# Attention on one core: the order of value products and transposes on TensorE

**Trace summary.** How to read it: one execution, slowest core, us unless ns; L and a number is a source line. 1 busy time by engine, 2 the same in 40 slices (tenths; PEclk the granted TensorE clock), 3 DMA queues, 4 the chain that set the end, 5 groups by cost and what they waited for, 6 DMA issues and landing times. The chain is left out here.

```text
span 4366.6 us, 90061 instructions
## 1 busy us (share of the span) xinstructions
PE 4098.0 (94%) x35860; PEld 3240.5 (74%) x35860; DVE 2886.7 (66%) x3738; ACT 2287.8 (52%) x3306; POOL 2287.6 (52%) x990
## 2 busy tenths in 40 slices
PE   3997899999999999999999985999999999999977
PEld 2775677777777777777777764888888888888853
DVE  3664788888888888888888864344443434554436
ACT  1121688888888788887888842333222311221113
POOL 0100888898998888888988922222222111112105
PEclk7998999999999999999999997999999999999978
DMA  3778999999999899998998855000001300210032
GB/s 119 287 277 279 336 340 324 345 331 335 345 327 332 316 329 345 321 332 322 339 333 316 298 172 173 20 20 20 20 20 39 104 20 20 77 46 30 20 110 78
DMA packets 315886, 896.82 MB, mean 205 GB/s; under 512 B 41540, under 2 KB 140868, under 8 KB 246020
## 3 DMA queue, kind: packets, MB, share of 16 engines
q1 hardware_dynamic: 293476, 833.17, 54.6%
q0 software_dynamic: 11808, 43.91, 2.8%
q10 hardware_dynamic: 10368, 16.79, 1.1%
HBM read 776.31 MB, written 109.05 MB: 203 GB/s over the span
## 5 line engine op out<-in xcount | busy, mean ns | idle before, releaser
L671 POOL TENSOR_TENSOR scores<-scores,mask 128x2048 f32<-128x2048 f32 x448 | 1827.9, 4122 | 291.9 <-DMA scores<-in_fside_Bx16xSxS 291.6
L772 DVE CUSTOM_DVE_ANT_0 scores<-ps_s,scores 128x2048 f32<-128x2048 f32 x512 | 1173.4, 2292 | 272.2 <-PE ps_s L686 142.6
L696 PE MATMUL ps_t<-ident,scores 128*128 128x128 f32 x8192 | 1118.5, 280 | 3.1 <-DVE probsT L779 1.7
L696 PEld LDWEIGHTS ps_t<-ident,scores 128*128 128x128 f32 x8192 | 886.0, 141 | 242.7 <-DVE probsT L779 128.4
L798 ACT ACTIVATE scores<-scores,neg_top 128x2048 f32<-128x2048 f32 x512 | 1026.4, 2005 | 42.6 <-DVE neg_top L772 33.1
L779 DVE COPY probsT<-ps_t 128x512 f32<-128x512 f32 x1024 | 694.0, 688 | 9.5 <-PE ps_t L696 8.4
L686 PE MATMUL ps_s<-keys,queries 128*128 128x512 f32 x2048 | 651.4, 436 | 47.9 <-DMA keys<-scratch_k 21.5
L1250 ACT ACTIVATE act_out<-up,b 128x512 f32<-128x512 f32 x256 | 176.2, 688 | 988.8 <-PE up L127 988.6
L805 ACT ACTIVATE probsT<-ps_t 128x512 f32<-128x512 f32 x1024 | 551.6, 589 | 60.2 <-PE ps_t L696 52.2
L730 PE MATMUL ps_pv<-probsT,values 128*32 128x128 f32 x16384 | 556.0, 276 | 0.9 <-DVE probsT L779 0.9
L730 PEld LDWEIGHTS ps_pv<-probsT,values 128*32 128x32 f32 x16384 | 418.6, 109 | 87.0 <-issue 86.4
(11 more groups left out here) (316 smaller groups left out, 5166.9 us busy)
## 6 DMA issues: line engine op xcount, KB each, us to landing
scores<-in_fside_Bx16xSxS SPq DMA_DIRECT2D x512, 1024.0 KB, 7.5
mask<-scratch_mask SPq DMA_DIRECT2D x128, 512.0 KB, 8.8
queries<-scratch_q SPq DMA_DIRECT2D x512, 64.0 KB, 4.0
keys<-scratch_k SPq DMA_DIRECT2D x128, 256.0 KB, 7.6
mask_rows<-in_mask_Bx1xSxS_bk POOLq DMA_DIRECT2D x8, 2048.0 KB, 10.6
scratch_mask<-mask_rows POOLq DMA_DIRECT2D x32, 512.0 KB, 5.9
x_ffn<-scratch_x SPq DMA_DIRECT2D x16, 1024.0 KB, 5.6
scratch_x<-x_ffn SPq DMA_DIRECT2D x16, 1024.0 KB, 4.3
```

The costliest lines, as they stand in the source:

```text
L671: pool.tensor_tensor(scores[:, n % SLOTS], scores[:, n % SLOTS], mask[:, it % 2], ALU.add).then_inc(masked.sem, 1)
L696: last = pe.transpose(ps_t[:, bank, i * P:(i + 1) * P], scores[:, slot, kt * P:(kt + 1) * P], ident[:])
L772: dve.tensor_tensor_reduce(out=part, in0=ps_s[:], in1=part, scale=-1.0, scalar=-LOW, op0=ALU.add, op1=ALU.min, accum_out=neg_top[:, n % HG ...
```

**Starting point.**

| what | value |
|---|---|
| median of 3 runs | 4367.52 us (4364.67 to 4371.28) |
| the profiled execution | 4368.14 us, span 4366.6 us |
| busy share: PE, DVE, ACT, POOL | 94%, 66%, 52%, 52% |
| VectorE score passes (L772) starting in 1200 to 2200 us | 246, median 2292 ns |
| transfers in 1200 to 2200 us | 328.96 MB, mean 329 GB/s |
| ScalarE exponential (L798), mean of one | 2005 ns |
| ScalarE copy of a quarter (L805), mean of one | 589 ns |
| VectorE copy of a quarter (L779), mean of one | 688 ns |
| in the step of rows 1: last four transposes (weight loads) start, and what they follow | 1510.32 us, value products of 1509.31 us |

**Task.**

```python
scores = jnp.einsum('bhqd,bhkd->bhqk', q / math.sqrt(HEAD_DIM), k)
scores = scores + attention_bias                  # (2, 16, 2048, 2048) f32, read once
scores = jnp.where(src_mask, -jnp.inf, scores.astype(jnp.float32))
probs = jax.nn.softmax(scores, axis=-1).astype(v.dtype)
ctx = jnp.einsum('bhqk,bhkd->bhqd', probs, v)
```

**Modification.** The value products of a step now come directly behind its score products; all four quarters of the head before last are turned after them, in one function.

```diff
-                def turn_most(n, slot):
+                def turn_all(n, slot):
                     before = exists(n - 1, n_heads)
                     pe.wait_ge(exp_done.sem, exp_done.at(n))
                     if before:
...
                         pe.wait_ge(moved_act.sem, moved_act.at(2 * (n - 1) + 1))
                     turn(n, slot, 1, 1)
                     turn(n, slot, 2, 2)
-
-                def turn_last(n, slot):
                     pe.wait_ge(moved_act.sem, moved_act.at(2 * n))
                     turn(n, slot, 3, 0)
...
                     if exists(p, n_heads):
                         qk(p, s, gp, new_group, pair, body)
-                    if exists(p - 2, n_heads):
-                        turn_most(p - 2, (s - 2) % SLOTS)
                     pv(p, s, gp, new_group, pair)
                     if exists(p - 2, n_heads):
-                        turn_last(p - 2, (s - 2) % SLOTS)
+                        turn_all(p - 2, (s - 2) % SLOTS)
```

**Outcome.** The edit cost 0.77% of the run time.

The changed kernel takes 4400.18 us, median of 4 runs (4393.28 to 4406.03), against 4366.1 us (4364.26 to 4371.28) of the kernel before. The ratio is 1.0077, with a 95% interval of 1.0061 to 1.0093. The profiled executions have spans of 4396.8 and 4366.6 us, 30.2 us apart; from the first score pass of the attention to the last it is 2121.7 against 2091.2 us, so all of the difference lies in that stage.

What follows compares the result with a forecast made beforehand. A loop of score pass and score products (3.69 us) would bound plain steps at 3.70 to 3.80 us, with transfers close (3.90 us a head). Taking 0.13 us a head, 67 us, gave 4300 us, range 4270 to 4345.

Steps and rivals of the forecast that it cites:

- nothing is added: In the attention step: moving the value products removes one switch between kinds of matmul and adds no work.
- value products cover the 0.30 us: On TensorE before the twelve transposes: 1.01 us of value products fill the 0.30 us spent waiting for VectorE's copies.
- the loop of score pass and score products: What is left to pace a plain attention step: score pass, score products, score pass, 3.69 us, some 0.2 under 3.91.
- one run of sixteen transposes saves a switch: On TensorE in each step: one switch between kinds of matmul goes, with gaps of 0.17 to 0.20 us.
- the fourth quarter's wait: TensorE's last four transposes, now right behind the third quarter, need ScalarE's copy of the first quarter; a tenth of a us allowed.
- The strongest way to slower: Fourth quarter waits for ScalarE's copy behind a 2.0 us exponential; 0.3 us more a step gives about 4400 us; slower 0.07.
- The extra time of the masked step: The step in eight with the mask product keeps its extra of about 1.2 us.
- The limit of the transfers: Attention stage: 1.337 MB a head at 343 GB/s, estimated floor 3.90 us a head, at most about 85 us gain.

**Why the prediction was wrong.**

I forecast 4300 us, faster by 67, in a range of 4270 to 4345; it became 4400.18, slower by 34. Of the 100 us between the two, 67 are the forecast gain, which did not come (the step that failed in the sum, below); most of the other 34 is the following.

**Main cause of the slowdown: branches that used to be hidden.** TensorE's loop ends a body every eight heads. In the changed order the branch stands behind sixteen transposes, and ahead of the last four the instruction stream itself waits for ScalarE's copy of quarter 0, which comes at the last moment. The branch starts 0.10 us behind that release; itself and the register instructions behind it take 0.56 us until the next score products start. So there is hardly any queued work left to cover it: 0.30 us are lost at each of 52 near body ends (48 where the loop goes back, four where it is left), and each of the two far ones stands 2.3 us longer (6.81 instead of 4.49 us for one of them; there the branch itself is longer too, 6.42 us against 4.68). Before, the value products lay between that copy and the last transposes, and the wait for it was over long before. With the very same order of matmuls and the loop body cut behind the value products, the kernel took 4378.97 us, 21 less (25 by the ratios to the kernel before, 1.0077 and 1.0019). The prediction said that nothing is added and did not look at where the loop ends; this was the step that was missing altogether. Even with the branches hidden again the change would not have been faster: that kernel takes 1.0019 of the one before, 8 us more. The Trainium skill, "Runtime: NRT & Kernel Launch", section "Instruction fetch mechanics", says that a taken branch whose target lies outside the instruction memory's current window has to wait until the target has been fetched. The traces agree: within each far branch one packet of 16 KB lands on a queue of kind "instruction", and the branch ends 1.5 to 1.6 us behind it. While the near loops run, that queue is silent for long stretches (1300 to 1490 us in the changed kernel), so at nearly all near branches no such packet comes.

**The step that failed in the sum: "value products cover the 0.30 us".** The sum took the idle time of the weight loads ahead of the transposes (0.30 us, ended by VectorE) as time of TensorE, so that only the loop of score pass and score products (3.69 us) would be left. But the matmuls of the score products run on for 1.17 us from their start, and in the kernel before the first transposing matmul already started 1.03 us behind them. With VectorE's copy halved in the kernel before, the weight load came 0.25 us sooner, the first transposing matmul only 0.02 us, and the step fell from 3.91 to 3.83 us only (4336.36 us in all). So 0.08 us were to be had, not 0.30. TensorE's own work without the waits takes 3.83 to 3.84 us in either order, more than the 3.69 us of that loop, so the loop did not set the pace of a plain step. And the value products start 1.13 us behind the score products, 0.08 more than the transposes did, with no wait that the trace shows.

**Right: one run of sixteen transposes saves a switch.** I had put 0.17 to 0.20 us on it. Without any wait the sixteen take 1.70 us, against 1.46 + 0.39 = 1.85: 0.15 us saved.

**Right in size, but then no longer covered by a gain: ScalarE's copy.** I had allowed a tenth of a microsecond for the fourth quarter's wait. It is 0.09 us in each step: with that copy cut to 128 of 512 columns the changed kernel took 4342.39 us, and the same cut in the kernel before did nothing (ratio 0.9996). The plain step is thus 0.08 (later value products) - 0.15 (one run) + 0.09 (the copy) = 0.02 us longer: 3.93 instead of 3.91. The change swapped a 0.08 us wait for VectorE for a 0.09 us wait for ScalarE. With those two waits cut short, both orders take the same: 1.13 + 1.01 + 1.70 = 3.84 us in the new one, 0.80 + 1.63 + 1.01 + 0.39 = 3.83 in the old.

**The strongest way to slower named the right wait and the right time, 4400 us, by the wrong sum.** I had the fourth quarter's wait stall every step by 0.3 us more than I thought. It stalls a step by 0.09 us, and holds up the branch besides. That the time came out at 4400 is luck: 0.3 us more in each of 512 steps on top of 4300 us would be 4454. The extra time of the masked step was off too, 0.86 us before and 0.92 after instead of 1.2, but the sum did not use it.

**The limit of the transfers was not what stopped it.** In the changed kernel the transfer engines are busy 0.89 to 0.96 of the middle of the stage, taken in stretches of 200 us, so they still had something left. When both the copy's wait and the open branches were removed (4341.57 us), TensorE's stretches were as short as hoped, but TensorE's matmuls now stood 9.0 us for ScalarE (its weight loads 16.3), which waited for late stores of the context. So at about 30 us under the kernel before, transfers may well be the next limit, as the estimate of 3.90 us a head said; seven steps of 3.83 us and a masked one of 4.77 make 3.95 a head. That they are is not shown.

**What to carry to other kernels.**

Idle time of TensorE's weight loads isn't idle time of TensorE: here 0.30 us of it were worth 0.08. The matmul rows, whose ends are modelled, err the other way: they show hardly any idle time ahead of the transposes (3.1 us in all before, 0.8 after), though the waits cost 0.08 and 0.09 us in each of some 500 steps. So look at both, and take the price of a wait from a run in which its releaser is cut short. Before moving work in a loop body, look at what stands between the last wait of the instruction stream and the branch back; if it is little, the branch comes into the open, and the loop can be cut elsewhere without changing the order of the work.

**What I had not expected of the hardware.**

A far branch is not one fixed cost. In the changed kernel its own record is 6.42 and 6.51 us long, in the kernel before 4.68 and 4.89, and with the loop body cut behind the value products, the order of the work being the same, 4.20 and 3.95:

```profile
L751 PEldq COMPARE_BRANCH  x3: 76/3952/4197, 1484.2 to 2533.5; - x3
```

The lost cover explains only a part of the 2.3 us, then; most of it is that the branch itself is longer. The traces show where: the instruction packet inside it starts 4.01 us behind the branch's start in the changed kernel (2.28 in the kernel before, 1.71 with the body cut elsewhere), and 1.53, 1.52 and 1.61 us lie between its end and the branch's. In the changed kernel, for 0.2 us from 1494.5 us on:

```profile
q8 instruction: 1, 0.02, 27.5%
```

That the queue is TensorE's is read from this timing. From the last release of the stream to the first work behind the branch it is 7.2 to 7.6 us in these two orders (6.8 and 7.0 in the kernel before with VectorE's copy halved). Why the packet comes when it does, no run here shows.

Standing still has a second price: the granted clock. After the 6.81 us it is 0.54 in the first 3.45 us of score products, so mostly at the lower of the two levels (1.2 GHz), then 1.00 again, at the higher. The windows of the changed kernel, in order: the stretch before the stand, the stand, the masked score products, the work behind them; the columns are the stretch and its length, busy us and count of PE, PEld, DVE, ACT and POOL, the granted clock, the transfer engines' busy share, and GB/s.

```profile
1480.00:1488.00 8.00, 8.00 (x113) 6.48 (x116) 7.18 (x8) 7.10 (x11) 8.00 (x3) 1.00 0.94 357
1488.80:1497.40 8.60, 2.09 (x20) 1.71 (x16) 2.81 (x4) 3.51 (x6) 6.70 (x2) 0.79 0.77 282
1497.45:1500.90 3.45, 3.44 (x8) 1.46 (x8) 0.00 (x0) 0.00 (x0) 3.25 (x1) 0.54 0.08 28
1501.00:1505.00 4.00, 4.00 (x57) 3.24 (x60) 3.59 (x4) 2.21 (x4) 4.00 (x2) 1.00 0.02 6
```

The masked score products take 3.53 us there and 2.05 elsewhere, 1.5 us more, and so it is in the kernel before (3.25 against 1.75). The Trainium skill, "TensorE: Matmul & The Clock Gate", section "Part 1: The HAM clock gate", describes such a gate between 1.2 and 2.4 GHz; these rows agree with the two levels.
